# A four-layer recurrent network: row changes re-planned in three layers, local attention's probabilities in another buffer, one shift of values issued later

**Trace summary.** The page is one execution under the profiler, slowest core; times in us unless marked ns, Lnnn a source line. Parts: engine busy times, 40 slices in busy tenths (PEclk is TensorE's granted clock), DMA queues, the critical chain, the costliest instruction groups (busy, mean ns, idle before and its releaser), DMA issues. The chain is left out here.

```text
span 4180.5 us, 79738 instructions
## 1 busy us (share of the span) xinstructions
PE 3646.5 (87%) x29896; PEld 2052.8 (49%) x29896; DVE 2644.4 (63%) x5977; ACT 2156.3 (52%) x4999; POOL 867.3 (21%) x1071
## 2 busy tenths in 40 slices
PE   5988978888989996799899999989888998888987
PEld 3656654444545453333333343345555665555565
DVE  5667646565555654777777777647565665664766
ACT  3555544544555554365565665654554554454454
POOL 1111001000010001223233142135212331431421
PEclk8999988989988998799999999999999999999999
DMA  3221211111101101101111011012120230321212
GB/s 108 61 51 37 71 30 47 41 29 24 44 18 44 29 13 64 50 20 48 29 43 34 23 39 34 13 41 62 36 74 23 62 82 8 81 61 28 55 42 55
DMA packets 149543, 183.52 MB, mean 44 GB/s; under 512 B 34568, under 2 KB 102216, under 8 KB 145832
## 3 DMA queue, kind: packets, MB, share of 16 engines
q1 hardware_dynamic: 143268, 171.01, 15.5%
q10 hardware_dynamic: 5892, 7.41, 0.7%
HBM read 91.69 MB, written 34.08 MB: 30 GB/s over the span
## 5 line engine op out<-in xcount | busy, mean ns | idle before, releaser
L1375 ACT ACTIVATE prob<-ps_st 128x512 f32<-128x512 f32 (+3 forms) x2432 | 1124.3, 510 | 1110.9 <-PE ps_st L1312 589.5
L1408 DVE TENSOR_REDUCE mhalf<-mx 128x1 f32<-128x512 f32 (+3 forms) x2064 | 1254.4, 652 | 575.2 <-PE mx L1349 319.1
L1346 PE MATMUL mx<-ks,qs 56*128 56x512 bf16 (+4 forms) x2304 | 629.9, 367 | 137.7 <-DVE g_tok L1983 52.5
L1283 PE MATMUL ps_st<-qs,ks 59*128 59x512 bf16 (+4 forms) x2432 | 624.4, 352 | 50.6 <-ACT prob L1375 36.2
L1269 PE MATMUL ps_o<-prob,vst 128*32 128x256 f32 (+3 forms) x6512 | 596.6, 447 | 0.8 <-ACT prob L1375 0.4
L1283 PEld LDWEIGHTS ps_st<-qs,ks 75*128 75x128 bf16 (+1 forms) x2432 | 192.0, 97 | 407.9 <-ACT prob L1375 275.7
L1346 PEld LDWEIGHTS mx<-ks,qs 72*128 72x128 bf16 (+1 forms) x2304 | 192.6, 100 | 402.9 <-DVE mhalf L1408 76.1
L1458 POOL COPY vst<-v_tok 128x256 f32<-128x256 f32 x48 | 19.9, 418 | 1158.4 <-PE ps_o L1269 1141.7
L3337 ACT ACTIVATE o<-ps,nm,lrq 128x128 f32<-128x128 f32 x512 | 227.1, 461 | 51.3 <-DVE nm L3454 24.7
L1269 PEld LDWEIGHTS ps_o<-prob,vst 128*32 128x32 f32 x6512 | 136.9, 110 | 223.1 <-issue 124.9
L1290 PE MATMUL ps_st<-qx,kx 64*128 64x512 bf16 x1024 | 210.6, 390 | 0.0
(11 more groups left out here) (483 smaller groups left out, 6560.1 us busy)
## 6 DMA issues: line engine op xcount, KB each, us to landing
qs<-q_scr SPq DMA_DIRECT2D x186, 96.0 KB
ks<-k_scr SPq DMA_DIRECT2D x90, 192.0 KB
lkt<-o SPq DMA_DIRECT2D x256, 64.0 KB, 2.0
lve<-lv SPq DMA_DIRECT2D x24, 512.0 KB, 4.8
lqt<-o SPq DMA_DIRECT2D x160, 64.0 KB, 2.0
tabs<-local_tables SPq DMA_DIRECT2D x4, 2048.0 KB, 7.7
k_scr<-part SPq DMA_DIRECT2D x30, 256.0 KB, 3.1
lqt<-o ACTq DMA_DIRECT2D x96, 64.0 KB, 2.1
```

Source lines behind the costliest of these rows:

```text
L1283: return nc.tensor.matmul(score_bank(GH * b + n)[:, 0:q1 - q0], ks[g % 2][row:row + R + 3, lane, kt * P:(kt + 1) * P], qs[g % 2][row:row + ...
L1346: last = nc.tensor.matmul(bank[:, j * w:(j + 1) * w], qs[g % 2][row:row + R, hf, lane, (t - 4 * hf) * P:(t - 4 * hf + 1) * P], ks[g % 2][r ...
L1375: nc.scalar.activation(prob[:, b % PROBS, h, 0:q1 - q0], ps_st[:, u % 3, 0:q1 - q0], ACT.Exp, scale=scale).then_inc(S["exped"], 1)
L1408: nc.vector.tensor_reduce(mhalf[:, hf, h0:h0 + heads, t - 4 * hf, part], bank[:, 0:heads * (k1 - k0)].rearrange("p (n w) -> p n w", n=head ...
```

**Timings so far.**

| What | Value |
|---|---|
| Median of 3 runs | 4165.23 us (4162.58 to 4172.28) |
| The profiled execution's own time | 4182.44 us |
| Its span | 4180.5 us |
| TensorE matmul busy | 3646.5 us (87%) |
| VectorE busy | 2644.4 us (63%) |
| ScalarE busy | 2156.3 us (52%) |
| GpSimd busy | 867.3 us (21%) |
| Exponentials of local attention, ScalarE | 227.1 us, 512 of 461 ns |

**Reference program.**

```python
x = L0_attn_query
for layer in range(4):
    xn = _layernorm(x, axis=-1)
    s = attention_of_layer(xn)      # causal band, causal, full (with an MLP), state-space scan
    g = _silu(ffn_of_layer(xn))     # RWKV, top-2 of 8 experts, switch with capacity 80, local transformer
    x = x + s * g

def _layer(x, ...):                 # of the local transformer, DEPTH = 2, 8 heads of 64, window 64
    q, k, v = split(shift_token(x) @ wqkv)
    q, k = l2norm(q) * qs, l2norm(k) * ksc
    q, k = rotary_xpos(q, k)
    o = local_attention(q, k, v)    # each block of 64 queries sees its own 64 keys and the 64 before
    x = x + o @ wo
    h = layer_norm(shift_token(x)) @ w1 + b1
    a, g = split(h)
    return x + (a * gelu(g)) @ w2 + b2
```

**Patch.** In the first three layers the planned times move: statistics of an arriving row by 3 units earlier (third layer: 3, 3.5 and 4.5), the departing row's SiLU from share 0.3 of its pause to 0.05, and in the second layer the two halves of the router's logits are 0.4 apart instead of 2.4, with all that follows them 2 earlier. In a local block the probabilities go into `x[1]` instead of buffer 0 of `o`, and the first exponential waits for the last rotation instead of a placing. The negated maxima have four buffers instead of two, the clock-keeping matmuls ahead of the first transposes are 8 instead of 12, the inverse norms of the second half of the queries are formed after the first tile, and the second shift of values is issued behind the last placing instead of ahead of the last 16.

```diff
 class Arrival, normalise
-        yield self.time(self.first) - 7.0
+        yield self.time(self.first) - 10.0
...
-        yield self.time(self.first) - 4.0
+        yield self.time(self.first) - 7.0
 class TwiceNormed, normalise
-        yield self.time(self.first) - 9.0
+        yield self.time(self.first) - 12.0
...
-        yield self.time(self.first) - 5.0
+        yield self.time(self.first) - 8.5
...
-        yield self.time(self.first) - 2.0
+        yield self.time(self.first) - 6.5
 class Departure, scalar
-            yield self.clock.inside(self.mark if self.inside is None else self.inside.mark, 0.3 + 0.01 * n)
+            yield self.clock.inside(self.mark if self.inside is None else self.inside.mark, 0.05 + 0.01 * n)
 class Router (the 2.4, 5.6 and 3.6 of rows after the first become apart, apart + 3.2, apart + 1.2)
-    route_at = 8.0
+    route_at, apart = 8.0, 2.4
 class MoeFfn(Router)
+    apart = 0.4
 local_block
-            nm = net.tmp("nm", [P, 2, 4])
-            pr, ptr = (o[:, k, :, :].rearrange("p s (i c) -> p s i c", i=4) for k in range(2))
+            nm = net.tmp("nm", [P, 4, 4])
+            pr, ptr = (a.rearrange("p s (i c) -> p s i c", i=4) for a in (x[1], o[:, 1, :, :]))
...
-                        if k == NT - 2:
-                            shift_values(sp, 1)
                         for n, s in ((k + 1, 0), (k, 0), (k, 1)) if k < NT - 2 else ((k + 1, 0), (k + 1, 1), (k, 0), (k, 1)):
                             finished(sp, n, s)
                             for b in range(4):
                                 place(sp, n, s, b)
-                        if k == 2:
-                            shift_values(sp, 0)
+                        if k in (2, NT - 2):
+                            shift_values(sp, k // 4)
...
-                                keep_clock(net, pt[:, 0, :], 3)
+                                keep_clock(net, pt[:, 0, :], 2)
...
                         if u == 0:
-                            act.wait_ge(placed[0], 256)
+                            act.wait_ge(S["rot"], 2 * NT)
...
-                        if u >= 2:
-                            dve.wait_ge(S["exped"], 4 * (u - 1))
-                        nc.vector.tensor_reduce(nm[:, g, :], ps[:, t % 2, g, :, :], AX.X, ALU.max, negate=True).then_inc(S["raw"], 1)
+                        if u >= 4:
+                            dve.wait_ge(S["exped"], 4 * (u - 3))
+                        nc.vector.tensor_reduce(nm[:, u % 4, :], ps[:, t % 2, g, :, :], AX.X, ALU.max, negate=True).then_inc(S["raw"], 1)
...
                     k_units(NT - 2)
-                    inverse_q(1)
                     for t in range(NT):
...
                         copies(2 * t + 1)
+                        if t == 0:
+                            inverse_q(1)
```

More of the change, by code:

```diff
@@ L1811, in logits_at @@
     def logits_at(self, n):
-        return self.route_at - 0.6 + (0.01 if self.row == 0 else 2.4) * n
+        return self.route_at - 0.6 + (0.01 if self.row == 0 else self.apart) * n
     def route_scalar(self, act, temp):
         S = self.S
-        yield self.route_at + (2.0 if self.row == 0 else 5.6)
+        yield self.route_at + (2.0 if self.row == 0 else self.apart + 3.2)
         act.wait_ge(S["ff_soft"], self.of("ff_soft", 4))
@@ L1828, in route_vector @@
                                     gate_b.unsqueeze(1).broadcast_to([P, 4, E]), ALU.add).then_inc(S["ff_soft"], 1)
-        base = self.route_at + (1.0 if self.row == 0 else 3.6)
+        base = self.route_at + (1.0 if self.row == 0 else self.apart + 1.2)
         step = 0.4 if self.row == 0 else 0.8
@@ L3336, in _ @@
                         for i in range(4):
-                            nc.scalar.activation(pr[:, g, i, :], ps[:, t % 2, g, i, :], ACT.Exp, bias=nm[:, g, i:i + 1],
+                            nc.scalar.activation(pr[:, g, i, :], ps[:, t % 2, g, i, :], ACT.Exp, bias=nm[:, u % 4, i:i + 1],
                                                  scale=norm[t][:, i // 2, g, i % 2:i % 2 + 1],
@@ L3452, in maxima @@
                             dve.wait_ge(S["small"], 2 * (u // 8) + 2)
-                        m = nm[:, g, :].rearrange("p (a b) -> p a b", a=2)
+                        m = nm[:, u % 4, :].rearrange("p (a b) -> p a b", a=2)
                         nc.vector.tensor_tensor(m, m, norm[t][:, :, g, :], ALU.mult).then_inc(S["max"], 1)
```

**Predicted.** Local attention was taken as bound by its start and the last placings, later tiles by the round of TensorE, VectorE and ScalarE. Gains of 24 us there and 4 us in row changes take 4165 to 4137 us, range 4114 to 4160.

**Outcome.** Change in run time: -0.72%.

The changed kernel took 4142.56 us (median of 5 runs, 4132.47 to 4153.87) against 4170.66 us (5 runs, 4162.58 to 4177.94): ratio 0.9928, 95% interval 0.9905 to 0.9951. By the ratio that is 30 us less (0.0072 of 4170.66; 20 to 40 us by the interval), by the two medians 28.1 us.

A forecast was written before the change was run, and what follows sets the result against it.

The forecast's parts named there:

- The start: Local attention, before the exponentials: nearly all of ScalarE's 22.3 us wait for placings over 8 starts goes.
- The second gate: Local attention, fifth tile's scores: bound by SyncE's issue of the last placings, this gate moves by 1.2 to 3.2 us.
- The sum: Whole kernel: 24 us from local attention plus 4 us from row changes, so 4165 becomes 4137 us.
- the later tiles keep their pace: Local attention's later tiles: set by the round of TensorE, VectorE and ScalarE; four buffers of maxima help only first units.
- its term: Local attention: 3 us gained a block, 24 us in all.
- the other term: Row changes of the first three layers: queues reordered, no work removed; 4 us gain, between 12 gained and 8 lost.
- the fewer clock-keeping matmuls: Local attention, ahead of the first transposes: twelve took 3.27 us; four fewer give back about 1 us.

**Why the prediction was right.**

**The main cause.** The whole change took 30 us off 4171 us by the ratio and 28.1 by the medians; forecast were 28. Two edits in local attention give all of it that can be measured: with only the probabilities in another buffer and the second shift of values (two large DMAs) issued behind the last placing, the kernel took 4141.49 us against 4173.17 (ratio 0.9920). Alone they don't sum to that: with the buffer alone the kernel took 4185.74 us (ratio 1.0020), with the later shift alone 4163.27 us (0.9967), which makes 0.9987 together if each acted by itself. They open two gates in series in each of eight blocks of local attention. The first is the start of the exponentials, which waited for the placing of the rotated operands by DMA. The second is the scores of the fifth tile of 128 tokens, which need the last placings, and these are set by how fast SyncE issues them.

**The start.** The prediction said that nearly all of ScalarE's 22.3 us of waiting for placings at the eight starts would go. It all went: counted from ScalarE's read of the last norms of the queries, a point that every block of every kernel has, the first exponential came at 4.50 us on average and comes at 1.62 us in every block, right behind the load of the exponentials' table.

**The second gate.** It said that the gain isn't kept beyond the point where the last placings land, and that this point would move by 1.2 to 3.2 us: 1.2 for the shift's own two issues, 2 more if the shift slowed the eight placings behind it. The fifth tile's scores moved by 3.65 us (19.63 to 15.98), somewhat more. The reason it gave is borne out: with the shift alone moved, SyncE had issued the last placing at 14.28 us instead of 17.67, and the eight placings took 5.45 us on average instead of 7.65, 2.2 us less. It read this gate from a row whose wait of 0.86 us names ScalarE; the reading holds, because the exponentials that these scores need were done 1.7 us before them. But the kernel before waited for a placing there in five blocks of eight only: in the other three the late start alone held the fifth tile.

**The sum.** It took 3 us a block, 24 in all; the last exponential of a block came 3.49 us earlier, 27.9 in all. That the later tiles keep their pace held: from the sixth tile's scores to the last exponential it is 20.97 us in both kernels, so what is won by then stays to the end. That the total fits to within 2 us is partly luck: local attention gave 3.9 us more than its term, and the other term, 4 us for the row changes of the first three layers, is not shown at all.

**Where it was mis-sized.** It gave about 1 us to the fewer clock-keeping matmuls, which stand ahead of the first transposes, from 3.27 us for all twelve; that row counts nine, three more had run earlier, while ScalarE still waited. Eight take 1.90 us and twelve 2.76 us once the start is free. With all twelve kept and the other two edits made, ScalarE waits 0.4 us a block for the first transposes, and in the blocks in which nothing waits for a placing the fifth tile's scores begin at 15.30 to 15.76 us instead of 15.08. Over all blocks they begin at 16.13 us against 15.98, and the last exponentials at 43.33 against 43.27: where a placing ends last, an earlier transpose waits for it. For the row changes it took 4 us. Alone they measured between 15 us less and 2 us more (ratio 0.9984, 0.9963 to 1.0005), so this term is neither confirmed nor refuted. In the traces of before and after, the first three layers end at the same time within 0.7 us, while traces of unchanged code differ there by up to 19 us.

**What it didn't see.** It treated a start that runs ahead of the placings as useless at worst. It costs: with the buffer alone TensorE waited 30.7 us for placings in eight blocks, its granted clock fell from 1.00 to 0.50, the way from the fifth tile's scores to the sixth's took 7.69 us instead of 6.16, and the last exponential of a block came 1.33 us later than before although the first came 2.88 us earlier.

**What to carry to other kernels.**

When a wait is taken away, look for the next thing that the same stage waits for and move both; a gate that is nearly due hides behind the first one, and an edit tried alone may then look worthless. In a queue that issues transfers one after another, a large transfer needed late should stand behind the small ones needed soon: here it cost 1.2 us for its own issue and 2.2 us for those behind it.

**What the runs showed of the hardware that I had not expected.**

A matrix engine made to wait doesn't only lose the wait. With the probabilities in another buffer and the shift still in front, TensorE stood still for some 4 us in front of the fifth tile's scores; the granted clock of that stretch was 0.68, of the next one, with TensorE busy 3.85 of 4.00 us, 0.50, which is 1.2 GHz, and the scores took 1.99 instead of 1.10 us. With the whole change it still happened in the first and third block, after idle times of 1.34 and 2.13 us at that gate (1.01 instead of 0.59 us for the two mask matmuls), and in the fifth after 1.05 us, where the clock fell while the scores ran (0.68, then 0.50); it did not in the second after 1.32 us. The kernel before had it in the sixth and eighth block, after 1.67 and 2.59 us, and not in the fourth after 1.37 us. So the length of that last wait alone doesn't tell whether the clock falls. The Trainium skill, "TensorE: Matmul & The Clock Gate", Part 1 on the HAM clock gate, names these two levels, 1.2 GHz as the idle default and 2.4 GHz when activity lifts the gate; these traces agree, with 0.50 (1.2 GHz) after the pause and 0.98 in the stretch behind.

The issue of a small transfer isn't free for the queue that issues it: eight placings of 64 KB occupied SyncE for 5.72 to 6.13 us in the changed kernel's first block, about 0.7 us each, and for 7.97 us, 1.0 us each, right behind the shift in the kernel before. Why they are slower there no run shows; that the place behind the shift does it is shown by the later shift alone (7.65 against 5.45 us on average).
